# The setup of an attention kernel in another order, with the key rotation on another engine

### Which function is being tuned?

```python
proj = quant4(x) @ ternary_weight(Wqkv_w).T + Wqkv_b
q = proj.reshape(B, N, h, dk).transpose(0, 2, 1, 3)
k = proj.reshape(B, h, N, dk)
v = proj.reshape(B, h, N, dk)
q, k = (rotary(q, N), rotary(k, N))
ql, kl = (q @ U, k @ U)
att = jnp.einsum('bhnr,bhmr->bhnm', ql, kl) / math.sqrt(dk)
y = jax.nn.softmax(att, axis=-1) @ v
```

### What does the change do?

Key rotation moves from GpSimd to VectorE. Ahead of the first unit only group 0 has its queries made (group 1 too before), and there ScalarE does the copies of XT and KT and the first (high) halves of KG and QT. Inside the units, keys of groups 2 to 7 are made in units 0 to 88, one group about every 16 units, and queries of groups 1 to 7 in units 98 to 163; before, both were made in turn, a group every 15 units. A table says after which task VectorE quantises and rotates. SP waits for each query group where it is first loaded, not for all of them.

```diff
-BEFORE = [(XT, 0, 0)]
-for _g in range(2):
-    BEFORE += [(PR, 0, _g), (PR, 1, _g), (XT, 0, _g + 1), (KT_, 0, _g), (KT_, 1, _g), (KG, 0, _g), (KG, 1, _g),
-               (KN, 0, _g)] + [(KM, 0, _g)] * (_g % 2) + [(QT_, 0, _g), (QT_, 1, _g), (QN, 0, _g)]
-BEFORE += [(PR, 0, 2), (PR, 1, 2), (XT, 0, 3)]
+BEFORE = [(XT, 0, 0), (PR, 0, 0), (PR, 1, 0), (KT_, 0, 0), (KT_, 1, 0), (XT, 0, 1), (KG, 0, 0), (KG, 1, 0),
+          (QT_, 0, 0), (QT_, 1, 0), (PR, 0, 1), (PR, 1, 1), (KN, 0, 0), (QN, 0, 0), (KT_, 0, 1), (KT_, 1, 1),
+          (KG, 0, 1), (KG, 1, 1), (KN, 0, 1), (KM, 0, 1), (XT, 0, 2), (PR, 0, 2), (PR, 1, 2)]
 SETUP_AT = {}
-for _g, _u in zip(range(2, NQ), range(-2, 100, 15)):
-    _at = [(_u, PR, 0, _g), (_u + 1, PR, 1, _g), (_u + 4, XT, 0, _g + 1), (_u + 8, KT_, 0, _g), (_u + 9, KT_, 1, _g),
-           (_u + 10, KG, 0, _g), (_u + 11, KG, 1, _g), (_u + 13, KN, 0, _g), (_u + 14, KM, 0, _g), (_u + 17, QT_, 0, _g),
-           (_u + 18, QT_, 1, _g), (_u + 21, QN, 0, _g)]
...
+for _g, _xt, _pr, _kt, _kg, _kn, _km in ((2, 0, 0, 1, 3, 7, 0), (3, 9, 10, 16, 18, 22, 24), (4, 23, 25, 34, 36, 40, 0),
+                                         (5, 41, 42, 48, 50, 54, 56), (6, 55, 57, 66, 68, 72, 0),
+                                         (7, 73, 74, 80, 82, 86, 88)):
...
+for _g in range(1, NQ):
+    _u = 88 + 10 * _g
+    SETUP_AT.update({_u: (QT_, 0, _g), _u + 1: (QT_, 1, _g), _u + 5: (QN, 0, _g)})
+
+AFTER = {(PR, 1, 0): [("keys", 0), ("quantise", 1), ("queries", 0)], (QN, 0, 0): [("quantise", 2)], (KM, 0, NQ - 1): [("queries", 1)]}
+for _g in range(1, NQ):
+    AFTER[PR, 1, _g] = [("keys", _g)]
+    if 2 <= _g < NQ - 1:
+        AFTER[KG, 1, _g] = [("quantise", _g + 1)]
+    if _g < NQ - 1:
+        AFTER[QN, 0, _g] = [("queries", _g + 1)]
...
-KEYS_AT, CONSTS_AT = {1: 26, 2: 57, 3: 86}, {1: 29, 2: 60, 3: 89}
+KEYS_AT, CONSTS_AT = {1: 24, 2: 56, 3: 88}, {1: 27, 2: 59, 3: 91}
...
         def setup_act(act, what, i, g):
 
+            use = USE[what, i, g]
+            bank = PS[:, bank_number[use], :]
+            if use < len(BEFORE) and what in (XT, KT_, KG, QT_):
+                act.wait_ge(setup_full, use + 1)
+                if what == XT:
...
+                    act.copy(qTb[:, :, :].rearrange("p a b -> p (a b)"), bank.bitcast(BF16)).then_inc(qT_saved, 1)
+                elif what == KT_:
...
+                    act.copy(rkT[:, i, :], bank).then_inc(rk_saved, 1)
+                else:
...
+                    act.copy(hl[:, 0, i, :], bank).then_inc(high, 1)
...
+        def rotate_keys(v, s, g):
+            t = [TP[:, k * QW:(k + 1) * QW].rearrange("p (h k f) -> p h k f", h=TQ // HT, f=HALF) for k in range(4)]
...
+            for k, (x, y) in enumerate(((even, cos), (odd, sin), (even, sin), (odd, cos))):
+                s.did(v.tensor_tensor(t[k], x, y, ALU.mult))
+            s.settle()
+            if g:
+                v.wait_ge(setup_full, USE[KT_, 1, g - 1] + 1)
+            v.tensor_tensor(rkv[:, :, :, 0:HALF], t[0], t[1], ALU.subtract).then_inc(rk_ready, 1)
+            v.tensor_tensor(rkv[:, :, :, HALF:DK], t[2], t[3], ALU.add).then_inc(rk_ready, 1)
...
                     v.wait_ge(proj_saved, g + 1)
-                    if g + 1 < NQ:
-                        quantise(v, s, g + 1)
...
+            for task, n in AFTER.get((what, i, g), []):
+                if task == "quantise":
+                    quantise(v, s, n)
+                elif task == "keys":
+                    rotate_keys(v, s, n)
+                else:
+                    rotate_queries(v, s, n)
...
-                if unit % KT == 5 and b + 1 < NB_ALL:
-                    if b + 1 == NBLK:
-                        for g in range(1, NQ):
-                            sp.wait_ge(q_out[g], 64)
-                            sp.wait_ge(qn_out[g], 16)
+                if unit % KT == 17 and b + 1 < NB_ALL:
+                    if (b + 1) % NBLK == 0:
+                        sp.wait_ge(q_out[(b + 1) // NBLK], 64)
+                        sp.wait_ge(qn_out[(b + 1) // NBLK], 16)
                     load_queries(sp, at, b + 1, (b + 1) // NBLK)
...
+                    sp.wait_ge(q_out[0], 64)
+                    sp.wait_ge(qn_out[0], 16)
+                    load_queries(sp, first, 0, 0)
                     sp.wait_ge(consts_out[0], 16)
...
-            for g in range(NQ):
-                src = keys_of(V17[:, g * TQ:(g + 1) * TQ, :, 0:DK])
-                even, odd = src[:, :, :, 0:DK:2], src[:, :, :, 1:DK:2]
-                pool.wait_ge(proj_saved, g + 1)
-                if g:
-                    pool.wait_ge(rk_ready, 2 * g)
-                pool.tensor_tensor(t[0], even, cos, ALU.mult).then_inc(pool_rot, 1)
...
```

More of the change, by code:

```diff
@@ L54 @@
 XT, PR, KT_, KG, KN, KM, QT_, QN = "XT", "PR", "KT", "KG", "KN", "KM", "QT", "QN"
-BEFORE = [(XT, 0, 0)]
-for _g in range(2):
-    BEFORE += [(PR, 0, _g), (PR, 1, _g), (XT, 0, _g + 1), (KT_, 0, _g), (KT_, 1, _g), (KG, 0, _g), (KG, 1, _g),
-               (KN, 0, _g)] + [(KM, 0, _g)] * (_g % 2) + [(QT_, 0, _g), (QT_, 1, _g), (QN, 0, _g)]
-BEFORE += [(PR, 0, 2), (PR, 1, 2), (XT, 0, 3)]
-SETUP_AT = {}
-for _g, _u in zip(range(2, NQ), range(-2, 100, 15)):
-    _at = [(_u, PR, 0, _g), (_u + 1, PR, 1, _g), (_u + 4, XT, 0, _g + 1), (_u + 8, KT_, 0, _g), (_u + 9, KT_, 1, _g),
-           (_u + 10, KG, 0, _g), (_u + 11, KG, 1, _g), (_u + 13, KN, 0, _g), (_u + 14, KM, 0, _g), (_u + 17, QT_, 0, _g),
-           (_u + 18, QT_, 1, _g), (_u + 21, QN, 0, _g)]
[L65 to L68, removed]
+BEFORE = [(XT, 0, 0), (PR, 0, 0), (PR, 1, 0), (KT_, 0, 0), (KT_, 1, 0), (XT, 0, 1), (KG, 0, 0), (KG, 1, 0),
+          (QT_, 0, 0), (QT_, 1, 0), (PR, 0, 1), (PR, 1, 1), (KN, 0, 0), (QN, 0, 0), (KT_, 0, 1), (KT_, 1, 1),
+          (KG, 0, 1), (KG, 1, 1), (KN, 0, 1), (KM, 0, 1), (XT, 0, 2), (PR, 0, 2), (PR, 1, 2)]
@@ new lines @@
+SETUP_AT = {}
+for _g, _xt, _pr, _kt, _kg, _kn, _km in ((2, 0, 0, 1, 3, 7, 0), (3, 9, 10, 16, 18, 22, 24), (4, 23, 25, 34, 36, 40, 0),
+                                         (5, 41, 42, 48, 50, 54, 56), (6, 55, 57, 66, 68, 72, 0),
+                                         (7, 73, 74, 80, 82, 86, 88)):
+    for _u, *_v in ((_xt, XT, 0, _g), (_pr, PR, 0, _g), (_pr + 1, PR, 1, _g), (_kt, KT_, 0, _g), (_kt + 1, KT_, 1, _g),
+                    (_kg, KG, 0, _g), (_kg + 1, KG, 1, _g), (_kn, KN, 0, _g), (_km, KM, 0, _g)):
+        if tuple(_v) not in BEFORE and (_v[0] != KM or _g % 2):
+            assert _u not in SETUP_AT
+            SETUP_AT[_u] = tuple(_v)
@@ L190, in postln_block @@
         x_used, q_ready, proj_saved, qT_saved = sem("x_used"), sem("q_ready"), sem("proj_saved"), sem("qT_saved")
-        rq_ready, rk_ready, pool_rot = sem("rq_ready"), sem("rk_ready"), sem("pool_rot")
+        rq_ready, rk_ready, rk_saved = sem("rq_ready"), sem("rk_ready"), sem("rk_saved")
         setup_full, setup_read = sem("setup_full"), sem("setup_read")
@@ L408, in setup_pe @@
             elif what == KG:
-                pe.wait_ge(setup_read, USE[KT_, i, g] + 1)
+                pe.wait_ge(rk_saved, 2 * g + i + 1)
                 ins = pe.matmul(bank, gblk[:, :], rkT[:, i, :], start=True, stop=True)
@@ L421, in setup_act @@
         def setup_act(act, what, i, g):
+            use = USE[what, i, g]
[4 more added lines that the diff above has]
+                    if g:
+                        act.wait_ge(setup_full, USE[PR, 1, g - 1] + 1)
+                    act.copy(qTb[:, :, :].rearrange("p a b -> p (a b)"), bank.bitcast(BF16)).then_inc(qT_saved, 1)
+                elif what == KT_:
+                    if g:
+                        act.wait_ge(setup_full, USE[KG, i, g - 1] + 1)
+                    act.copy(rkT[:, i, :], bank).then_inc(rk_saved, 1)
+                else:
+                    hl, high, out, count = (khl, k_high, k_out, 128) if what == KG else (qhl, q_high, q_out, 64)
+                    if i == 0 and g:
+                        act.wait_ge(out[g - 1], count)
+                    act.copy(hl[:, 0, i, :], bank).then_inc(high, 1)
             if what == KG and i == 1:
@@ L463, in rotate_queries, with keys_of @@
             v.tensor_tensor(rq[:, :, :, HALF:DK], t[2], t[3], ALU.add).then_inc(rq_ready, 1)
+        def keys_of(x):
+            return x.rearrange("p i c f -> p (i c) f").rearrange("p (h k) f -> p h k f", h=TQ // HT)
+        def rotate_keys(v, s, g):
+            t = [TP[:, k * QW:(k + 1) * QW].rearrange("p (h k f) -> p h k f", h=TQ // HT, f=HALF) for k in range(4)]
+            cos, sin = (rotk[:, k, :].rearrange("p (k f) -> p k f", f=HALF).unsqueeze(1).to_broadcast(
+                [P, TQ // HT, HT * H, HALF]) for k in range(2))
+            rkv = keys_of(rk[:, :, :, :])
+            src = keys_of(V17[:, g * TQ:(g + 1) * TQ, :, 0:DK])
+            even, odd = src[:, :, :, 0:DK:2], src[:, :, :, 1:DK:2]
+            if g:
+                v.wait_ge(rk_ready, 2 * g)
+            for k, (x, y) in enumerate(((even, cos), (odd, sin), (even, sin), (odd, cos))):
```

(41 more changed lines are left out.)

### Where does the old version spend its time?

How to read it: one execution, slowest core, us unless ns; L and a number is a source line. 1 busy time by engine, 2 the same in 40 slices (tenths; PEclk the granted TensorE clock), 3 DMA queues, 4 the chain that set the end, 5 groups by cost and what they waited for, 6 DMA issues and landing times.

```text
span 2774.9 us, 39861 instructions
## 1 busy us (share of the span) xinstructions
PE 2511.7 (91%) x15898; PEld 1040.0 (37%) x15898; DVE 643.5 (23%) x1241; ACT 2093.3 (75%) x2317; POOL 313.9 (11%) x317
## 2 busy tenths in 40 slices
PE   2678899999999999999999999999977999999998
PEld 1222222222222222222222222222216888888887
DVE  6565410000000000000000000000005665565653
ACT  0467799999999999999999999999972222222222
POOL 2121249994000000000000000000000000000000
PEclk9789999999999999999999999999988999999999
DMA  2333366664323332333233233323321011100100
GB/s 80 99 91 105 98 139 145 153 145 100 66 56 72 66 63 57 66 71 64 59 66 66 58 70 66 66 55 66 68 40 33 1 23 23 23 11 12 23 8 17
DMA packets 101196, 179.56 MB, mean 65 GB/s; under 512 B 31344, under 2 KB 56976, under 8 KB 101024
## 3 DMA queue, kind: packets, MB, share of 16 engines
q1 hardware_dynamic: 91168, 154.16, 26.4%
q0 software_dynamic: 9856, 23.07, 3.5%
HBM read 151.68 MB, written 25.49 MB: 64 GB/s over the span
## 4 chain that ended last, share of the span: by engine, by line
ACT 32%; issue 31%; PE 31%; DVE 5%; ACTq 1%; DMA 0%; SPq 0%; DVEq 0%
ACT PB L572 32%; PE PS L829 17%; PE PS L814 4%; PE PS L280 2%; PE PS L841 2%; PE PS L271 2%; DVE xq L442 1%; PE PS L410 1%; ACTq L570 1%; PE PS L406 1%; DVE xq L479 0%; DVE TD L458 0%; DVE mx L438 0%; DVE V L484 0%; PE PS L795 0%
## 5 line engine op out<-in xcount | busy, mean ns | idle before, releaser
L572 ACT ACTIVATE PB<-PS 128x1024 f32<-128x1024 f32 x2048 | 1884.6, 1219 | 79.0 <-PE PS L271 77.7
L280 PE MATMUL PS<-PB,V 128*17 128x512 f32 x8192 | 1085.8, 602 | 0.5 <-ACT PB L572 0.3
L271 PE MATMUL PS<-QSL,KSL 49*128 49x512 f32 x4096 | 754.1, 446 | 118.0 <-DMA KSL<-KSD 3.9
L271 PEld LDWEIGHTS PS<-QSL,KSL 49*128 49x128 f32 x4096 | 307.0, 186 | 1062.1 <-ACT PB L572 1041.1
L593 DVE STREAM_TRANSPOSE accS<-PS 128x512 f32<-128x512 f32 x32 | 22.9, 716 | 1660.7 <-PE PS L280 1660.7
L904 ACT ACTIVATE hfr<-PS,s 128x512 f32<-128x512 f32 x128 | 86.8, 689 | 300.5 <-PE PS L829 300.4
L280 PEld LDWEIGHTS PS<-PB,V 128*17 128x17 f32 x8192 | 136.1, 95 | 374.7 <-issue 360.2
L829 PE MATMUL PS<-hidden_ar,wh1r 128*128 128x512 f32 x1024 | 237.5, 391 | 0.0
L829 PE MATMUL PS<-hidden_br,wh2r 128*128 128x512 f32 x1024 | 235.3, 390 | 0.0
L829 PEld LDWEIGHTS PS<-hidden_br,wh2r 128*128 128x128 f32 x1024 | 191.7, 188 | 39.5
L829 PEld LDWEIGHTS PS<-hidden_ar,wh1r 128*128 128x128 f32 x1024 | 190.6, 188 | 40.2 <-DVE hfr L993 0.8
(11 more groups left out here) (131 smaller groups left out, 902.3 us busy)
## 6 DMA issues: line engine op xcount, KB each, us to landing
KSL<-KSD SPq DMA_DIRECT2D x256, 256.0 KB
KSL<-KSD SPq DMA_DIRECT2D x256, 128.0 KB
yq<-in_mlp POOLq DMA_DIRECT2D x44, 256.0 KB, 4.0
QSL<-QSD SPq DMA_DIRECT2D x64, 132.0 KB
KSD<-khl SPq DMA_DIRECT2D x64, 128.0 KB
QSD<-qhl SPq DMA_DIRECT2D x32, 256.0 KB
xg<-in_x SPq DMA_DIRECT2D x8, 512.0 KB, 7.2
QSL<-QSD SPq DMA_DIRECT2D x64, 64.0 KB
```

The source lines that it names most:

```text
L271: ins = pe.matmul(PS[:, 2 * (pair % SLOTS) + e, :], KSL[r, q % 2, s, k * P:(k + 1) * P], QSL[r, b % 2, s, :], start=True, stop=True, tile_ ...
L280: ins = pe.matmul(ACC[i * VW:i * VW + DK + 1, :], V17[:, HT * h + u, c, :], PB[:, (2 * unit + i // 2) % RING, (i % 2) * QW:(i % 2 + 1) * Q ...
L572: act.activation(PB[:, pair % RING, :], PS[:, slot:slot + 2, :].rearrange("p a b -> p (a b)"), ACT.Exp).then_inc(at["probs_ready"], 1)
```

### How long did it take before?

| | us |
|---|---|
| time, median of 3 (lowest, highest) | 2773.14 (2770.94, 2775.63) |
| profiled execution, time | 2776.77 |
| its span | 2774.9 |
| ScalarE busy | 2093.3 (75%) |
| of it exponentials, L572, x2048 | 1884.6 |
| ScalarE idle ahead of them | 79.0, of it 77.7 for scores (L271) |
| TensorE busy | 2511.7 (91%) |
| VectorE busy | 643.5 (23%) |
| GpSimd busy | 313.9 (11%) |

### What did the forecast say?

ScalarE's exponentials were taken to bound the kernel once started, VectorE's chain the time before. 2773 - 28 (start) - 27 (stalls) + 2 (group 1's queries) gave about 2720 us; predicted 2721, between 2704 and 2742.

### What happened to the run time?

The edit saved 2.2% of the run time.

| | before | after |
|---|---|---|
| time, median, us | 2773.21 | 2711.79 |
| lowest to highest | 2770.94 to 2775.63 | 2710.81 to 2713.36 |
| span of the profiled execution | 2774.9 | 2711.6 |
| first exponential starts | 106.88 | 81.93 |
| ScalarE idle ahead of exponentials, without the gap before the first | 79.0 - 16.7 = 62.3 | 40.5 - 20.1 = 20.4 |

The ratio is 0.9779, with a 95% interval from 0.9762 to 0.9796: 61.4 us less. The two traces split their 63.3 us in this way: the start is 25.0 us earlier; from the first exponential to the last it takes 1915.9 us for 1955.8, 39.9 less; the MLP behind takes 1.6 us more (2711.6 - 1997.8 for 2774.9 - 2062.7). In the new file the exponentials are L637 (L572 before), the scores L280 (L271), the quantising L468 (L442).

A forecast was written before the change was run, and what follows sets the result against it.

The forecast's parts named there:

- The bound: Attention: from the first exponential on, ScalarE's 1885 us of exponentials bound, idling only where TensorE's scores are late.
- The start: Ahead of the first exponential: it starts near 79 us instead of 106.88, 28 us gained.
- the 18 us: From group 1's keys to the first exponential: stores 5.11 us, landing 3, key loads 3.60, then queries and constants.
- What made the keys early: Setup chain: VectorE rotation, ScalarE copies and group 1's queries leaving bring group 1's keys to about 60 us from 78.93.
- The pauses inside: Behind the first exponential: ScalarE's stalls of 60.7 us become some 33, 27 us gained.
- The reason that was given: Setup inside units: TensorE waits for projections, quantising, rotated queries; two or more units before use end most of four 8-10 us pauses.
- The loss that stays: Behind the first exponential: TensorE's own setup work still costs about 30 us.
- ScalarE's added work: Inside the units: group 1's queries, no longer made ahead of the start, add about 2 us.
- The engine: Ahead of the start: while GpSimd rotates keys, VectorE's four quantising steps take 5.25 us instead of 1.14.
- The other way: Inside units VectorE is late for bank 7, TensorE stalls 10 us more per group: about 2785 us; slower: chance 0.02.

### Why the prediction held, and which of its terms were off

The forecast was 2721 us with a range from 2704 to 2742; 2711.8 was measured, from 2773.2 before. The main cause is that pauses of ScalarE in the units went away: its idle time after its first exponential fell from 62.3 to 20.4 us. The earlier start gave 25.0 us. In what follows the start is the start of the first exponential, and the idle time inside is what ScalarE stands idle ahead of the later exponentials. Bank 7 is the one bank of results that all setup products inside the units share: VectorE must read it before TensorE can fill it again.

**The bound.** It was said that ScalarE's exponentials bound attention, so that only an earlier start or fewer pauses count. Their busy time is 1884.6 us before and 1885.8 after, and between the two traces (63.3 us apart, the medians 61.4) the time went down by what start (25.0 us) and idle time (41.9 us) gave, less 2.0 us inside, where ScalarE has one task of 1.06 us more (group 1's) and 1.2 us more of exponentials, and less 1.6 us in the MLP. This held.

**The start.** Foreseen were keys of group 1 at about 60 us instead of 78.9, then some 18 us to the first exponential, which was put at 79: 28 us gained. The keys were ready at 57.8 and the start came at 81.9: 25.0 gained. The step that was off is the 18 us; it took 24.2. Its first part held: the stores were put at 5.1 us of issue and 3 to land, and the first load is issued 8.45 us behind the first store. The loads were counted as little more than their time of issue, some 10 us to the exponential, and took 15.7: they are issued from 66.2 to 74.1 us and the first scores start at 81.1, with the DMA engines busy for 0.95 of the time from 66 to 81. Loading the second tile of keys behind everything that the first unit needs brought the start to 77.2 us and the time to 2707.8. Before, VectorE's work on the next groups lasted until 105.8 us and the first scores followed it at 106.0, so the loads didn't show.

**What made the keys early.** Named were the rotation on VectorE, the copies on ScalarE, and the queries of group 1 leaving the chain. With the copies back on VectorE these keys were stored 8.9 us later and the start was 90.0 us, 8 later. With the rotation back on GpSimd they came 5.9 us later and the start was 87.5, 5.6 later. Together that is 14.8 of the 21.2 us by which the keys are earlier; the rest was not taken apart. The queries of group 1 can have no share in it: before, their rotation began at 81.99 us, behind the store of the keys at 78.93. They stood only ahead of the next projection, on the way to the start. With them put back, but at the end of the list, the start was 80.7, no later; their old place alone was not tried.

**The pauses inside, the main cause.** Foreseen were 27 us from pauses that end because each product now has two or more units before its use. The idle time inside fell by 41.9 us, from 62.3 to 20.4, the largest part of the 61.4. That the order is its cause is shown from both sides: the new order with keys still rotated on GpSimd has 26.5 us of idle time inside and takes 2723.6 us; the old order with keys rotated on VectorE has 60.4 and takes 2769.4, 4.3 us less than before. And in the old order alone, one task (the quantising of the next group) moved behind the read of bank 7 took 25.2 us of idle time away and 24.6 us of time. Before, VectorE wrote the projection, then quantised, and read bank 7 only 9.95 us later, while TensorE stood for 8.5 us and ScalarE for 10.5.

The reason that was given, waits for projections, quantising and rotated queries and too few units between a product and its use, names the right engine but not the mechanism. TensorE waited for a bank to be read. The two halves of a group's queries stand one unit apart in both kernels; what changed is that from a projection to the next product into bank 7 it is now 5 to 8 units (groups 3 to 7) and was one, and that the quantising stands behind a group's keys. So the direction was right for a reason that was right only in part, and the size was missed by 15 us; the total is inside the range since the range was wide enough for that.

Of the 41.9 us the moved quantising shows 25.2. Most of the rest lies in one place, the second pause, where ScalarE waits 12.3 us before and still 14.5 with the quantising moved, in part for a load of keys; the changed kernel, which makes these keys some units earlier, has no such wait. That the earlier keys are the reason is likely, but not shown: no run has them alone.

The pauses had a second cost, which is part of the same idle time: after the one that ended at 157.5 us TensorE's granted clock was 0.50 until about 159, and four score products took 1.22 us and not 0.73. From 108 to 360 us the mean granted clock was 0.91 before, from 84 to 360 us it is 0.99 in the changed kernel.

**The term that was mis-sized.** The loss that stays was put at about 30 us, for TensorE's own setup work, and the idle time inside at some 33; it is 20.4. That was too much, since work of TensorE that is spread thinly between units costs ScalarE less than its length: TensorE's setup products inside the units take 49.0 us in the changed kernel, and up to 400 us ScalarE has 40 waits after its first exponential, of less than half a microsecond on average. The same error seen from the other side is that the pauses were counted too low: in the trace of before the waits of over 3 us after the first exponential are 10.47, 3.35, 3.66, 3.21, 10.46, 3.13 and 8.96, together 43.2 us, and in the changed kernel none is over 1.3. What is left beside them was 19.1 us before, much as now. This term (15 us of gain too little) and that of the start (3 too much) partly offset each other. ScalarE's added work and the MLP took 3.6 us, where 2 were foreseen, and the two traces lie 1.9 us further apart than the medians; so the time came out 9 us below the forecast.

**The engine.** The forecast ascribed the slow quantising (5.25 us for 1.14) to GpSimd, and that is so: it is 1.14 us whenever GpSimd is idle. But inside the units of the old order its removal brought little, as the rotation on VectorE takes most of the time that the collision had taken (8.6 us from the projection's write to the bank's read, for 9.95). The collision did lengthen the pauses: with the keys rotated on VectorE in the old order, the last group had only that rotation, and no quantising, ahead of the read, 5.0 us from write to read, and a pause of 5.3 us. An estimate from that: the quantising of 3.6 us, had it met no GpSimd, would have left a pause of some 5 us in place of 10.5. No run has the quantising in its old place without a collision and without the rotation beside it. In the new order this collision doesn't occur inside the units even with the rotation on GpSimd (five quantisings of 1.14 us), so the order takes away the pause and what lengthened it. The move of the engine is worth 4.3 us in the old order and 11.8 in the new one.

**The other way.** A VectorE too late for bank 7 in every group, with 2785 us, did not come about. VectorE has room: in windows of 10 us between 100 and 270 us it is busy for 7.23 us at most in the changed kernel, where before the change the windows with pauses have 8.5 to 9.8 us. The risk itself was real, as the old order with the rotation on VectorE still has its pauses of about 9 us.

### What carries over to other kernels?

An engine that works its list in order is late by the sum of what stands ahead of a short, urgent task, and moving that task, or the long one in front of it, can be worth more than making either faster: look at what lies between a shared buffer's fill and its release. Another engine for the same work helped little here while the order stayed, so change the order first and then the engine. When the engines ahead of a start get faster, the loads become what is waited for: issue first what the first unit needs, and put work that is not urgent into their shadow.

### What did the runs show of the hardware?

VectorE's TENSOR_SCALAR on 128x256 takes 0.29 us (1.14 for four). Beside GpSimd's rotation each takes 1.3: in the first long pause of the kernel before, the four start at 146.30, 147.56, 148.87 and 150.21 us, each within 0.13 us of the start of one of GpSimd's instructions of 1.3 us (146.19, 147.43, 148.87 and 150.09). The small one ahead of them (L246) goes from 0.14 to 1.09 us, while another small one (L243), at 144.88, keeps its 0.17 there. TENSOR_REDUCE (1.22 and 1.21 us) and RECIPROCAL (0.18) are not longer beside GpSimd, and GpSimd's instructions take 1.26 to 1.36 us with a quantising beside them and 1.27 to 1.33 without. So the collision is one-sided here: it is VectorE's instruction that gets longer. The Trainium skill says in SBUF — State Buffer, section "Who interferes with whom", that VectorE and GpSimd share a port pair, that it is an exclusive lock for a whole instruction, and that tensor_scalar can take it but tensor_reduce never contends; with that the traces agree, with 1.22 us for the reduction and 1.3 for 0.29 in the other.

The same start list began its exponentials at 106.9 us in the trace of before and at 103.6 in that of the old order with only the quantising moved later. Two places make up nearly all of it: the four products for the keys of group 0 (L410) took 3.78 us in the first and 2.07 in the second, and those for group 1 took 3.47 and 2.06. The changed kernel's trace has 3.73 and 3.16 there, so it is closer to the trace of before in this. So a start is known to some 3 us from one trace, and a change of the start is read with that in mind; the 7.6 us by which the old order with keys on VectorE started earlier are less sure for that reason than its 4.3 us of time.

From the first scores at 81.1 us to about 89 us the changed kernel's TensorE is granted 0.50 of its clock, its level of 1.2 GHz: four score products take 1.22 us and later, at 1.00, 0.73. With the queries of group 1 in the gap ahead of the start, so that TensorE worked for some 3 us between 72.0 and 76.8 us, it was the same: 0.50 from 72 to 88 us, and 1.22 us.
